# Decoder megakernel: order of the first normalisation, PE fillers, last state products, projection before scores, and POOL clearing

## The edit

- VectorE scales the first half right after its own moments; PE runs 12 fillers instead of 10 before the first transposes and 6 instead of 1 before it waits for the inner weights, and transposes the second half after the first tap rows.
- Of the last state pair, POOL makes the first product and VectorE the second; POOL's products of the last but one pair each wait for their own scan.
- The first half's queries are projected one pair earlier, and their split into parts moves ahead on ACT and POOL.
- PE projects the second half ahead of the first scores.
- POOL's mask terms leave the second half's loop (one goes to the first half's loop, one behind the clearing); the clearing of `vaug` waits for the normalised second half; the mask is loaded behind the `soft` weights.

```diff
--- before.py
+++ after.py
@@ -55,7 +55,7 @@
 MASKED_SCORE = -1e9
 
 
-WARM_START, WARM_ROWS, WARM_COPY, WARM_NORM, WARM_GATHER = 10, 1, 2, 9, 4
+WARM_START, WARM_INNER, WARM_COPY, WARM_NORM, WARM_GATHER = 12, 6, 2, 9, 4
 WARM_MASK, WARM_DIVIDE, WARM_OWN_NORM, WARM_EXPS, WARM_EXPERTS, WARM_FEW = 4, 4, 8, 8, 9, 2
 EXP_LN_TABLES = 6
 
@@ -288,7 +288,7 @@
             zeroed parts_zeroed kz_zeroed rest_ready part_middle sq_term consts mv_ready var_ready rstd_ready shift_ready xn_ready xt_psum xt_ready res
             skip_ready wconv_ready rows_psum taps_added aexp acol_ready conv_psum z_psum z_copied xc_ready xcm_ready zs_ready
             ssm_psum dt_psum part_hi parts_ready relu_ready exp_ready soft_ready small_ready log_ready lr_ready du_ready delta_ready
-            b_psum c_psum da_ready c_ready dbu_ready h_ready hc_ready first_hc_ready last_hc_ready y_added
+            b_psum c_psum da_ready c_ready dbu_ready h_ready hc_ready first_hc_ready end_hc_ready0 end_hc_ready1 y_added
             edge_decays edges_ready edge_added yg_ready mix_out masked_ready identb_ready
             xk_full xk_high xk_rest xk_middle xk_low xk_slots xq_full xq_high xq_rest xq_middle xq_low xq_slots0 xq_slots1
             xq_psum xk_psum xv_psum xv_ready xv_taken xs_psum xa_ready xo_psum xo_ready x_out
@@ -373,7 +373,7 @@
                 sp.dma_start(w[pk]["all"][:, :], pack_d[pk]).then_inc(s["ld_" + pk], 16)
                 if pk == "inner":
                     sp.dma_start(valid[:, :], valid_d).then_inc(s["ld_valid"], 16)
-                if pk == "mixer":
+                if pk == "soft":
                     sp.dma_start(mask_i[:, 0, :, :], mask_d).then_inc(s["ld_mask"], 16)
                     sp.dma_start(mask_i[:, 1, :, :], maskr_d).then_inc(s["ld_mask"], 16)
 
@@ -486,7 +486,7 @@
 
             def weigh(p):
 
-                pool.wait_ge(s["h_ready"], 2 * p + 2)
+                pool.wait_ge(s["h_ready"], 2 * p + (2 if p + 2 < NB * PAIRS else 1))
                 pool.wait_ge(s["c_ready"], p + 1)
                 if p >= 2:
                     pool.wait_ge(s["y_added"], p - 1)
@@ -494,6 +494,7 @@
                 if p + 2 == NB * PAIRS:
 
                     for k in range(2):
+                        pool.wait_ge(s["h_ready"], 2 * p + k + 1)
                         nc.gpsimd.tensor_tensor(hc[:, p % 2, k], hst[:, 2 * i + k],
                                                 cbc[:, p % 2, k:k + 1, :].to_broadcast([P, DH, S]),
                                                 ALU.mult).then_inc(s["first_hc_ready" if k == 0 else "hc_ready"], 1)
@@ -503,6 +504,14 @@
                                         .to_broadcast([P, 2, DH, S]), ALU.mult).then_inc(s["hc_ready"], 1)
 
 
+            def end_weigh():
+
+                pool.wait_ge(s["h_ready"], 2 * NB * PAIRS - 1)
+                pool.wait_ge(s["c_ready"], NB * PAIRS)
+                pool.wait_ge(s["y_added"], NB * PAIRS - 2)
+                nc.gpsimd.tensor_tensor(hc[:, 1, 0], hst[:, NS - 2], cbc[:, 1, 0:1, :].to_broadcast([P, DH, S]),
+                                        ALU.mult).then_inc(s["end_hc_ready0"], 1)
+
             def carried(first, pairs):
 
                 pool.wait_ge(s["edge_decays"], 1)
@@ -517,7 +526,13 @@
             ins.then_inc(s["skip_ready"], 1)
 
             for p in range(NB * PAIRS - 1):
+                if p == PAIRS + 5:
+                    less_high_queries()
+                if p == PAIRS + 6:
+                    low_queries()
                 weigh(p)
+                if p == 1:
+                    mask_terms(0)
                 if p == 4:
                     step_sizes(1)
                 if p == EARLY_EDGES - 1:
@@ -536,22 +551,17 @@
                     nc.gpsimd.tensor_tensor(vrd0[:, :, :], vp[:, 1, :].rearrange("p (g c) -> p g c", g=G),
                                             m["strips"].rearrange("p (o c) -> p o c", o=1).to_broadcast([P, G, P]),
                                             ALU.mult).then_inc(s["xv_ready"], 1)
-                if p == PAIRS + 1:
-                    mask_terms(0)
                 if p == PAIRS + 2:
                     norm(1, 0)
                     norm_shift()
-                if p == PAIRS + 3:
-                    mask_terms(1)
-                if p == PAIRS + 5:
-                    less_high_queries()
-                if p == PAIRS + 6:
-                    low_queries()
+            end_weigh()
             norm(1, 1)
+            pool.wait_ge(s["xn_ready"], at_ln(1, 1))
             nc.gpsimd.memset(tails[:, :, :, KR:32], 0.0).then_inc(s["pads_zeroed"], 1)
             nc.gpsimd.memset(vaug[:, :, :, :], 0.0).then_inc(s["zeroed"], 1)
             pool.wait_ge(s["zeroed"], 2)
             nc.gpsimd.memset(vaug[:, :, :, HD:HD + 1], 1.0).then_inc(s["zeroed"], 1)
+            mask_terms(1)
             norm(2, 0)
 
             def add_shares(k):
@@ -615,8 +625,8 @@
             v.memset(kz_last[:, :, :, :], 0.0).then_inc(s["kz_zeroed"], 1)
             v.memset(kz[:, :, :, :], 0.0).then_inc(s["kz_zeroed"], 1)
             moments(0, 0)
+            scaled(0, 0)
             moments(0, 1)
-            scaled(0, 0)
             scaled(0, 1)
             dve.wait_ge(s["ld_inner"], 16)
 
@@ -798,9 +808,8 @@
             dve.wait_ge(s["h_ready"], 2 * NB * PAIRS)
             dve.wait_ge(s["c_ready"], NB * PAIRS)
             dve.wait_ge(s["y_added"], NB * PAIRS - 2)
-            for k in range(2):
-                v.tensor_tensor(hc[:, 1, k], hst[:, NS - 2 + k], cbc[:, 1, k:k + 1, :].to_broadcast([P, DH, S]),
-                                ALU.mult).then_inc(s["last_hc_ready"], 1)
+            v.tensor_tensor(hc[:, 1, 1], hst[:, NS - 1], cbc[:, 1, 1:2, :].to_broadcast([P, DH, S]),
+                            ALU.mult).then_inc(s["end_hc_ready1"], 1)
             gated(1)
 
             def choose(layer, b):
@@ -1228,6 +1237,13 @@
                 decay(p, 1)
                 if p == EARLY_EDGES:
                     edge_decays()
+                if p == PAIRS + 5:
+                    act.wait_ge(s["xq_psum"], 1)
+                    for to, signal in ((qparts[:, 0, 0, :], "xq_high"), (q_rest[:, 0], "xq_full")):
+                        a.activation(to, ps[:, SILU_Q_BANK[0], 0:S], ACT.Identity, bias=xa["bq"]).then_inc(s[signal], 1)
+                if p == PAIRS + 6:
+                    act.wait_ge(s["xq_rest"], 1)
+                    a.copy(qparts[:, 0, 1, :], q_rest[:, 0]).then_inc(s["xq_middle"], 1)
                 rows_c(p)
                 if p == 0:
                     high_part(1)
@@ -1254,13 +1270,6 @@
                     shifted()
                 if p == PAIRS + 4:
                     xt_copy(1, 0)
-                if p == PAIRS + 5:
-                    act.wait_ge(s["xq_psum"], 1)
-                    for to, signal in ((qparts[:, 0, 0, :], "xq_high"), (q_rest[:, 0], "xq_full")):
-                        a.activation(to, ps[:, SILU_Q_BANK[0], 0:S], ACT.Identity, bias=xa["bq"]).then_inc(s[signal], 1)
-                if p == PAIRS + 7:
-                    act.wait_ge(s["xq_rest"], 1)
-                    a.copy(qparts[:, 0, 1, :], q_rest[:, 0]).then_inc(s["xq_middle"], 1)
 
             gates(1)
             query_sums(0)
@@ -1423,8 +1432,7 @@
             keep_warm(WARM_START, 0)
             pe.wait_ge(s["ld_first"], 16)
             norm(0, 0)
-            norm(0, 1)
-            keep_warm(WARM_ROWS, 0)
+            keep_warm(WARM_INNER, 0)
             pe.wait_ge(s["ld_inner"], 16)
 
             def tap_rows(b):
@@ -1477,6 +1485,7 @@
                 spread(C_BANK, p, NS, "c_psum")
 
             tap_rows(0)
+            norm(0, 1)
             convolved(0)
             tap_rows(1)
             pe.wait_ge(s["ld_mixer"], 16)
@@ -1512,7 +1521,7 @@
                     elif left:
                         pe.wait_ge(s["hc_ready"], p + 1)
                     else:
-                        pe.wait_ge(s["last_hc_ready"], k + 1)
+                        pe.wait_ge(s["end_hc_ready%d" % k], 1)
                     ins = mm(ps[:, Y_BANK[p // PAIRS], :], ident, hc[:, p % 2, k].rearrange("p a t -> p (a t)"),
                              start=False, skip_group_check=True)
                 ins.then_inc(s["y_added"], 1)
@@ -1603,13 +1612,13 @@
                     project(0)
                 if p == PAIRS + 4:
                     norm(1, 0)
-                if p == PAIRS + 5:
-                    silu_queries(0)
                 if p + 1 == NB * PAIRS:
                     pe.wait_ge(s["dbu_ready"], p)
                     keep_warm(WARM_GATHER, B_BANK[0])
                 if p >= 1:
                     gather(p - 1)
+                if p == PAIRS + 4:
+                    silu_queries(0)
 
             def scores(b, g):
 
@@ -1717,8 +1726,8 @@
                 ins.then_inc(s["kq_psum"], 1)
 
             gather(NB * PAIRS - 1)
+            project(1)
             scores(0, 0)
-            project(1)
             scores(0, 1)
             scores(0, 2)
```

## The computation

```python
x = x + mamba(layernorm(x), ...)                    # layer 0: depthwise conv, selective scan, 16 states
x = x + silu_cross_attention(layernorm(x), ctx, ctx, mask, ...)   # 16 heads of 8, 154 keys
x = x + top2_experts(layernorm(x), ...)
x = x + linear_attention(layernorm(x), ...)
x = x + softmax_cross_attention(layernorm(x), ctx, ctx, ...)
x = x + signature_experts(layernorm(x), ...)

# the two parts that the change touches
def step(h, inp):                                   # mamba
    dA, dBu, c = inp
    h = dA * h + dBu
    return h, jnp.einsum('bds,bs->bd', h, c)
y = (ys + x_conv * D) * silu(z);  out = y @ W_out.T
...
scores = jnp.einsum('bhqd,bhkd->bhqk', q, k) * SCALE        # silu_cross_attention
scores = jnp.where(mask == 0, -1e9, scores)
out = jnp.einsum('bhqk,bhkd->bhqd', silu(scores), v) ... @ Wo.T
```

## Where the time went without the edit

| | before |
|---|---|
| median of 3 runs | 193.27 us (192.64 to 193.63) |
| profiled execution, its own time | 193.06 us |
| its span, slowest core (core 2) | 191.2 us |
| spans of the cores | 187.2 to 191.2 us |
| PE busy | 164.3 us, 86% |
| DVE (VectorE) busy | 124.0 us, 65% |
| ACT (ScalarE) busy | 108.5 us, 57% |
| POOL busy | 68.7 us, 36% |
| chain that ended last | PE 42%, DVE 24%, ACT 11%, issue 11%, POOL 8% |

### Profiler output for the unedited kernel

How to read it: one execution, slowest core, us unless ns; L and a number is a source line. 1 busy time by engine, 2 the same in 40 slices (tenths; PEclk the granted TensorE clock), 3 DMA queues, 4 the chain that set the end, 5 groups by cost and what they waited for, 6 DMA issues and landing times.

```text
span 191.2 us, 2792 instructions; the slowest of 8 cores (187.2 to 191.2 us)
## 1 busy us (share of the span) xinstructions
PE 164.3 (86%) x923; PEld 97.2 (51%) x929; DVE 124.0 (65%) x275; ACT 108.5 (57%) x282; POOL 68.7 (36%) x72
## 2 busy tenths in 40 slices
PE   7799556798698979997969889989899998889992
PEld 2368422235355745542533744465357795346940
DVE  4557999999999999994344342437971015356345
ACT  3129996967867769895629466206745340148200
POOL 2111237749987988881230010002431000108010
PEclk9999988999999999999988999999999999999999
DMA  5899950000000000012002200000000000000000
GB/s 83 239 345 324 336 187 0 2 3 9 16 15 16 13 5 0 14 29 69 0 0 60 55 0 3 0 0 0 3 2 0 0 3 0 0 3 0 0 2 14
DMA packets 6894, 8.85 MB, mean 46 GB/s; under 512 B 2912, under 2 KB 5728, under 8 KB 6624
## 3 DMA queue, kind: packets, MB, share of 16 engines
q1 hardware_dynamic: 6880, 8.68, 15.4%
HBM read 7.24 MB, written 0.07 MB: 38 GB/s over the span
## 4 chain that ended last, share of the span: by engine, by line
PE 42%; DVE 24%; ACT 11%; issue 11%; POOL 8%; DMA 2%; POOLq 0%; SPq 0%; DVEq 0%; ACTq 0%
PE ps L1406 40%; DVE hst L743 8%; POOL hc L501 4%; ACT ps L1160 3%; DVE xn L606 2%; DMA x_res<-x 2%; PE ps L1414 1%; DVE dbu L728 1%; ACT hst L1293 1%; DVE relu_u L877 1%; DVE stat L591 1%; POOL att L356 1%; POOL rstd L409 1%; POOL masked L482 1%; DVE hc L958 1%
## 5 line engine op out<-in xcount | busy, mean ns | idle before, releaser
L501 POOL TENSOR_TENSOR hc<-hst,cbc 128x1024 f32<-128x1024 f32 x14 | 33.0, 2359 | 12.3 <-DVE hst L743 12.3
L409 POOL TENSOR_TENSOR rstd<-veps,mhalf 128x2 f32<-128x2 f32 x10 | 7.0, 704 | 79.5 <-DVE veps L601 79.5
L1406 PE MATMUL ps<-hc,w_first 128*128 128x512 f32 x64 | 31.5, 612 | 3.6 <-POOL hc L501 3.5
L1160 ACT ACTIVATE ps<-delta,acol 128x256 f32<-128x256 f32 x64 | 27.0, 471 | 4.4 <-DVE hst L743 4.3
L728 DVE TENSOR_TENSOR dbu<-du,ps 128x1024 f32<-128x1024 f32 x16 | 19.4, 1218 | 1.0
L743 DVE TENSOR_TENSOR_SCAN hst<-ps,hst,dbu 128x512 f32<-128x512 f32 x16 | 19.6, 1269 | 0.3 <-ACT ps L1160 0.3
L743 DVE TENSOR_TENSOR_SCAN hst<-ps,dbu 128x512 f32<-128x512 f32 x16 | 19.0, 1211 | 0.0
L1406 PEld LDWEIGHTS ps<-hc,w_first 128*128 128x128 f32 x64 | 11.1, 193 | 15.4 <-issue 7.9
L1406 PE MATMUL ps<-parts 128*128 128x512 bf16 x57 | 16.6, 428 | 1.7 <-DVE parts L614 1.2
L1406 PE MATMUL ps<-parts,pickb 128*128 128x256 bf16 x64 | 11.3, 283 | 5.5 <-ACT cbc L1173 5.5
L1305 ACT ACTIVATE att<-ps 128x512 f32<-128x512 f32 (+1 forms) x18 | 8.3, 526 | 6.8 <-PE ps L1406 6.8
(11 more groups left out here) (229 smaller groups left out, 335.7 us busy)
## 6 DMA issues: line engine op xcount, KB each, us to landing
w_soft<-pack_soft SPq DMA_DIRECT2D x1, 2060.0 KB, 16.5
w_xatt<-pack_xatt SPq DMA_DIRECT2D x1, 1041.0 KB, 10.4
q_slots<-qparts SPq DMA_DIRECT2D x16, 64.0 KB, 2.6
w_linatt<-pack_linatt SPq DMA_DIRECT2D x1, 897.0 KB, 18.6
w_moe<-pack_moe SPq DMA_DIRECT2D x1, 588.0 KB, 17.1
w_moe<-pack_moe SPq DMA_DIRECT2D x1, 580.0 KB, 19.3
w_mixer<-pack_mixer SPq DMA_DIRECT2D x1, 552.0 KB, 7.5
w_inner<-pack_inner SPq DMA_DIRECT2D x1, 512.0 KB, 5.3
```

The source lines that it names most:

```text
L409: nc.gpsimd.tensor_tensor(rstd[:, b, :], veps[:, b, :], mhalf[:, :], ALU.pow).then_inc(s["rstd_ready"], 1)
L501: nc.gpsimd.tensor_tensor(hc[:, p % 2], hst[:, 2 * i:2 * i + 2], cbc[:, p % 2].rearrange("p k (o t) -> p k o t", o=1) .to_broadcast([P, 2, ...
L1160: ins = a.activation(ps[:, DA_BANK[k], dh * S + dh:(dh + 1) * S], delta[:, b, dh, dh:S], ACT.Exp, scale=acol[:, dh, n:n + 1])
L1406: return nc.tensor.matmul(out, lhsT, rhs, start=start, stop=stop, **kw)
```

## Measured

New time over old: 0.9727, so faster.

The changed kernel takes 187.78 us (median of 4 runs, 187.54 to 188.48) against 193.20 us (192.64 to 193.63) of the kernel before; the ratio is 0.9727, 95% interval 0.9691 to 0.9763. By that ratio the gain is 5.3 us.

What follows compares the result with a forecast made beforehand. The prediction took the convolution at the start and the hand-over from the scans to the first masked attention to set the end where the change acts: 193.3 - 1.9 - 3.7 = 187.7 us, range 185.7 to 190.6.

Steps and rivals of the forecast that it cites:

- the start: First convolution: added fillers and an earlier first half close PE's pause, giving full clock before it; -1.9 us.
- the hand-over: From the scans to the first masked attention: earlier queries, projection first, split last products, unslowed normalised rows, clock kept; -3.7 us.
- the clock term: Behind PE's idle at the hand-over: the stretch at clock 0.50 mostly gone without the idle; 1.2 us.
- the split products: Last products of the scans, split: about 0.5 us earlier at the hand-over.
- PE hides much of the gain: Hand-over: of 3.2 to 4.2 us PE can use about 2.5, since scores before the transposes fill it.
- the mask terms: Leaving the second scan loop, where VectorE is nearly always busy: worth 0 to 0.2 us.
- The strongest way to the other side: No clock rise, convolution 1.8 us later; second clock drop moves, costing 2 us, hand-over -1.0; about 194.5 us; slower: 0.03.

## Review

### Why the prediction was right in sum, and where its terms were off

The prediction said -1.9 us at the start and -3.7 at the hand-over, 187.7 us; measured were 187.78. The main cause of the gain is the hand-over from the scans to the masked attention: with its queries, its order of projection and scores, and its clearing put back as before the kernel took 192.06 us, ratio 0.9944 against 0.9727, 4.2 of the 5.3 us. With the start alone put back it took 189.04 us, ratio 0.9813, 1.7 us more by the ratio and 1.3 by the median. The two sum to more than the whole, which is no surprise in the time of the slowest of eight cores.

**The start: right in direction and about in size.** Forecast were 1.9 us by a full clock before the first convolution. The last step ahead of the scans came 2.46 us earlier, slowest core against slowest core, but that is in part the luck of which core was last: averaged over the eight cores it came 1.33 us earlier (20.69 to 19.36). The convolution takes 1.9 to 2.0 us on all eight cores, where it took 2.0 to 3.6 before. The picture was too simple in one point: it held that PE hadn't risen yet. On the slowest core before, which the prediction read, that was so (transposes of 0.66 us). On four others it had risen, and fell again during or just behind the waits. Core 0 of the kernel before, timeline and then stretches:

```profile
6.30 0.41 PE L1414 MATMUL ps<-w_first,xn 128*128 128x128 f32 x2 [1.30 <-DVE xn L606]
7.14 0.44 PE L1414 MATMUL ps<-w_first,xn 128*128 128x128 f32 x2 [0.43 <-DVE xn L606]
...
8.65 1.23 PE L1406 MATMUL ps<-xnT,w_inner 128*128 128x259 f32 x2 [0.81 <-DMA w_inner<-pack_inner]
9.68 3.62 PE L1406 MATMUL ps<-xnT,wconv 128*128 128x256 f32 x8
```

```profile
6.00:8.00 2.00, 1.11 (x5) 0.47 (x5) 0.75 (x3) 0.75 (x2) 0.45 (x1) 0.91 0.80 258
8.00:10.00 2.00, 1.35 (x3) 1.11 (x4) 0.77 (x2) 0.00 (x0) 0.00 (x0) 0.50 0.99 262
```

The transposes take 0.41 and 0.44 us, full clock; after pauses of 1.30, 0.43 and 0.81 us the granted clock is 0.50 and the convolution takes 3.62. The Trainium skill, TensorE: Matmul & The Clock Gate, Part 1, says that the gate follows how busy PE has been recently, and that its measurement isn't restarted by a kernel; the trace agrees with the first, and the second would account for cores of one program differing, which no run here isolates. With the filler counts alone put back, and the new order kept, the kernel took 189.93 us: PE then waited 1.74 us for the inner weights, and four convolutions took 2.66 to 3.62 us. So the new order carries no gain without the added fillers; those fillers with the old order were not run.

**The hand-over: right in mechanism and nearly in size.** It is counted here from the gating of the second half, past the first half's masked attention, to the next layer's first scaling. Forecast was that the normalised rows of the second half come 3.2 to 4.2 us earlier, of which PE could use 2.5, and 1.2 us of clock. The rows were ready 3.2 us earlier after the gating (7.97 to 4.79 us), and the tail of the scans before it was 0.35 shorter, 3.5 us in all. The hand-over became 2.3 us shorter on cores with undisturbed clock (19.8 to 17.46) and 3.85 on the slowest core, whose clock had fallen (21.31 to 17.46), so the clock term was 1.5 instead of 1.2. In the tail 0.5 was set for the split products. Its 0.35 can't be put down to them: with the queries late again and the split kept, the tail was 5.92 us, as in the kernel before (5.90). The earlier product also cost something: POOL's first product of the last but one pair now begins ahead of the last added edge and holds it up, 0.71 instead of 0.14 us, on all eight cores. That PE hides much of the gain was right: the clearing put back alone slowed the scaling by 1.4 us and the hand-over by only 0.52. What the sum didn't say is how the parts depend on each other. Late queries with the scores first cost 0.9 us in the hand-over alone, the clearing 0.52, both together 2.25 plus the lost clock. A single part of such a chain looks cheap as long as another part leaves PE work to do.

**The step that failed: the mask terms.** The prediction held that moving them out of the second scan loop is worth 0 to 0.2 us, and it counted no cost for their new place in the first. The second loop is 27.7 us with them and without. The first loop (from the last step ahead of the scans to the first added edge) is 34.5 us on seven cores after, where it was 33.9 on seven before, 0.6 us more. There the mask terms push POOL's next products back by 0.66 us, and VectorE's series step then waits for POOL and takes 1.28 us instead of 0.67; with the mask terms put back the loop is 33.9 again on the six cores whose clock holds. By ratio that kernel was 0.3 points faster (0.9699 against 0.9727), as the 0.6 us would make it, but the intervals overlap.

On the slowest core the first loop took 1.7 us more than on the slowest core before (35.58 against 33.89), because PE's granted clock was 0.65 to 0.79 over 34 to 46 us, where another core had 1.00 again from 38 us, and in the end kept even VectorE waiting. That happened on one core before (35.58) and one after (35.58), so the change neither made nor cured it; it only decides which core is last. What sets it off stays open.

The strongest way to the other side was added up wrongly. It counted eight more fillers, where the diff adds seven (12 for 10, 6 for 1), and its parts, +1.8 at the start and -1.0 at the hand-over, make 194.1 us and not 194.5. Neither half of it came: the clock rose at the start on all eight cores, and the granted clock behind the hand-over was 1.00.

That the sum came within 0.1 us is luck. Between the two slowest cores the start gave 0.6 us more than forecast, the hand-over with the tail 0.5 more and the second loop 0.2, against 1.7 us not foreseen in the first loop; and which core comes last in an execution was not forecast at all.

### What to carry to other kernels

In front of a wait for a load, give PE fillers up to the landing, not only up to the first real matmul: a clock already risen was lost again on four of eight cores before, after pauses that added up to 1.1 to 2.5 us, while two others kept it over 1.0 to 1.3 us. Before moving work on POOL into a gap, look at which VectorE operations will then run beside it. When several orders are changed at one hand-over, judge them together, and read every core's stretches, since the slowest of eight hides a gain on the other seven.

### What the runs showed of the hardware

POOL held VectorE up for whole instructions, and its own took no longer for it (the clearing 1.80 us either way, the products 2.36 and 2.37). The scaling took 0.60 us alone and 1.98 beside a clearing of 1.80 us; the series step 0.67 and 1.28; an addition of 2 elements for each partition 0.14 and 0.71, when POOL's products began at 81.69, just ahead of it:

```profile
81.69 2.50 POOL L498 TENSOR_TENSOR hc<-hst,cbc 128x512 f32<-128x512 f32 x2
82.27 0.71 DVE L763 TENSOR_TENSOR dbu<-dbu,edge 128x2 f32<-128x2 f32 x1
...
83.11 1.28 DVE L753 TENSOR_TENSOR_SCAN hst<-ps,hst,dbu 128x512 f32<-128x512 f32 x1
```

The scans, which read PSUM, ran beside the same products at their usual 1.2 to 1.3 us. The Trainium skill, SBUF — State Buffer, on the two separate sides of SBUF, calls the port pair that VectorE and GpSimd share "an exclusive lock, not a bandwidth split". The rows agree: each slowed operation ended 0.02 to 0.55 us behind POOL's (the addition at 82.98 us, the first of the two products at 82.96).

A pause of PE of 1.76 to 1.78 us went with a stretch at half clock on four of eight cores before and on five of eight with the hand-over put back, and with none after a pause of 0.45 us. And the granted-clock column reads 1.00 at the very start, where the fillers take twice what they take later (0.43 us each against 0.24). On core 2 of the kernel before it still reads 1.00 over the convolution of 3.62 us, which takes 1.89 at full clock. There the durations tell the clock, not the column.
